# Transposes over 32-bit pairs, and a masked diagonal made by ScalarE, in a recommender tower

**Profile.** The page is one execution under the profiler, slowest core; times in us unless marked ns, Lnnn a source line. Parts: engine busy times, 40 slices in busy tenths (PEclk is TensorE's granted clock), DMA queues, the critical chain, the costliest instruction groups (busy, mean ns, idle before and its releaser), DMA issues.

```text
span 268.8 us, 4110 instructions
## 1 busy us (share of the span) xinstructions
PE 203.2 (76%) x1456; PEld 156.2 (58%) x1472; DVE 208.9 (78%) x265; ACT 154.7 (58%) x314; POOL 139.5 (52%) x132
## 2 busy tenths in 40 slices
PE   0542851574948678797978889897979897999996
PEld 0131530442635446585857667766767676788894
DVE  3796995799999997989898879898986998870100
ACT  2501715565573836676767677775768676873303
POOL 3877777778777888777777787671000000000000
PEclk9965895596797959999999999999999999999999
DMA  7631780100000000000000000000000000000000
GB/s 226 187 77 18 228 326 9 13 9 11 8 6 6 7 10 8 10 7 12 7 9 6 12 6 9 7 11 2 5 0 0 0 2 0 2 0 1 2 0 3
DMA packets 10985, 8.49 MB, mean 32 GB/s; under 512 B 6547, under 2 KB 10003, under 8 KB 10836
## 3 DMA queue, kind: packets, MB, share of 16 engines
q1 hardware_dynamic: 6148, 5.70, 6.8%
q0 software_dynamic: 4096, 1.06, 4.4%
q10 hardware_dynamic: 720, 1.46, 1.7%
HBM read 7.85 MB, written 0.01 MB: 29 GB/s over the span
## 4 chain that ended last, share of the span: by engine, by line
PE 48%; DVE 21%; issue 8%; ACT 5%; DVEq 0%; ACTq 0%
DVE stack L416 11%; PE h_ps L800 8%; PE sums_ps L832 8%; PE h_ps L807 7%; PE h_ps L801 7%; PE h_ps L985 3%; PE top_ps L857 3%; PE outer_ps L789 3%; ACT products_hi L531 3%; DVE one_hot L351 3%; PE top_ps L883 2%; DVE diag L460 2%; DVE parts L407 2%; DVE rest L402 1%; DVE products L431 1%
## 5 line engine op out<-in xcount | busy, mean ns | idle before, releaser
L316 POOL DMA_INDIRECT emb<-table,rows_sb x128 | 139.3, 1089 | 42.7 <-issue 38.4
L442 DVE TENSOR_TENSOR products_lo<-products,products_hi 128x1024 fp32r<-128x1024 f32 x64 | 59.5, 957 | 18.2 <-ACT products_hi L531 18.2
L531 ACT ACTIVATE products_hi<-products 128x1024 fp32r<-128x1024 f32 x64 | 51.8, 839 | 34.2 <-DVE products L431 33.1
L800 PE MATMUL h_ps<-products_hi,w_hi 128*128 128x512 f32 x96 | 45.1, 470 | 1.7 <-ACT products_hi L531 1.5
L431 DVE TENSOR_TENSOR products<-outer_ps,kept 128x1024 f32<-128x1024 f32 x32 | 40.9, 1277 | 6.4 <-ACT kept L531 4.7
L789 PE MATMUL outer_ps<-stack,select_sb 128*128 128x512 bf16 x34 | 12.9, 468 | 36.4 <-DVE stack L416 28.9
L801 PE MATMUL h_ps<-products_hi,w_lo 128*128 128x512 f32 x96 | 40.1, 418 | 0.0
L416 DVE STREAM_TRANSPOSE stack<-parts 128x512 bf16<-128x512 bf16 x16 | 38.2, 2388 | 0.7 <-DVE parts L407 0.2
L531 ACT ACTIVATE sums<-sums_ps 128x320 f32<-128x320 f32 x61 | 26.7, 437 | 15.0 <-PE sums_ps L832 13.9
L857 PE MATMUL top_ps<-sums,w_sb 128*128 128x128 f32 x234 | 31.5, 279 | 4.3 <-ACT hot_sb L531 2.7
L857 PEld LDWEIGHTS top_ps<-sums,w_sb 128*128 128x128 f32 x234 | 29.4, 191 | 4.9 <-issue 4.0
(11 more groups left out here) (103 smaller groups left out, 263.5 us busy)
## 6 DMA issues: line engine op xcount, KB each, us to landing
w_sb<-w SPq DMA_DIRECT2D x1, 2496.0 KB, 11.2
emb<-table,rows_sb POOLq DMA_INDIRECT x128, 2.3
wtop_sb<-wtop SPq DMA_DIRECT2D x2, 512.0 KB, 4.0
parts<-hot_sb SPq DMA_DIRECT2D x48, 7.0 KB
hot_all<-rows_dram SPq DMA_DIRECT2D x1, 672.0 KB, 7.3
sums<-hot_table ACTq DMA_DIRECT2D x1, 464.0 KB, 3.9
sums<-w_ab ACTq DMA_DIRECT2D x1, 448.0 KB, 4.5
sums<-w_ba ACTq DMA_DIRECT2D x1, 448.0 KB, 5.5
```

What stands on the lines that cost most here:

```text
L316: nc.gpsimd.indirect_dma_start(emb[k][:, j, :], None, table, bass.IndirectOffsetOnAxis(ap=rows_sb[:, n, j:j + 1], axis=0),).then_inc(gathe ...
L442: nc.vector.tensor_tensor(products_lo[h][:, tiles, :], products[h][:, tiles, :], products_hi[h][:, tiles, :].bitcast(F32), ALU.subtract).t ...
L531: return nc.scalar.activation(out_, in_, ACT.Copy)
L800: nc.tensor.matmul(h1_ps[:], w0_hi[:, w, :], hi, start=(w == 0), stop=False)
```

**Old kernel.**

- time, median of 3 runs: 271.35 us (271.27 to 271.68)
- the profiled execution's own time: 270.64 us
- its span in the profile: 268.8 us
- granted TensorE clock, mean: 0.917
- TensorE matmuls busy: 203.2 us (76% of the span)
- VectorE busy: 208.9 us (78%)
- ScalarE busy: 154.7 us (58%)
- GpSimd busy: 139.5 us (52%)
- chain that ended last, by engine: TensorE 48%, VectorE 21%, issue 8%, ScalarE 5%

**Task.**

```python
e = jnp.stack([tbl_f[ids[:, f]] for f in range(39)], axis=1)      # 512 x 39 x 16
h = e
for W in (W0, W1):                                                # 128 outputs each
    Wr = W[:, :, 0].reshape(128, 39, h.shape[1])
    h = jnp.einsum('bfd,bqd,hfq->bhd', e, h, Wr)
    outs.append(h)
z = jnp.sum(jnp.concatenate(outs, axis=1), axis=2)
h = jnp.concatenate([z, dense_ctx], axis=1)
h = jnp.maximum(h @ W_top1 + b_top1, 0.0)
h = jnp.maximum(h @ W_top2 + b_top2, 0.0)
y = h @ W_top3
```

**Change tried.** The transpose reads and writes its tiles as 32-bit elements, each a pair of neighbouring bf16 values, in place of single bf16 values. `spread_rows` moves from VectorE, where it was one multiplication of a broadcast row by broadcast masks, to ScalarE, where it is four activations of 128 x 160 with the mask column as the scale. In ScalarE's `step` it stands between the last `keep_sums` and `take_second`.

```diff
             def stack_parts(n, k, first):
...
-                nc.vector.transpose(stack[k % 2][:].rearrange("p b d -> p d b"),
-                                    parts[k % CHUNK_BLOCKS][:].rearrange("p c d -> p d c")) \
+
+                nc.vector.transpose(stack[k % 2][:].bitcast(F32).rearrange("p b d -> p d b"),
+                                    parts[k % CHUNK_BLOCKS][:].bitcast(F32).rearrange("p c d -> p d c")) \
                     .then_inc(stack_ready, 1)
...
-            def spread_rows(n, k):
-
-                dve.wait_ge(rows_done, n + 1)
-                if n > 1:
-                    dve.wait_ge(sums_done, SUMS * (n - 1))
-                rows = emb_rows_ps[:, None, :].broadcast_to([P, PER_TILE, GROUPS * SLOTS])
-                mine = masks_sb[:, 0:PER_TILE, None].broadcast_to([P, PER_TILE, GROUPS * SLOTS])
-                nc.vector.tensor_tensor(diag[k % 2][:], rows, mine, ALU.mult).then_inc(diag_ready, 1)
...
             (VectorE: the calls of spread_rows in the head, early_step and step are gone)
...
+            def spread_rows(n, k):
+
+                act.wait_ge(rows_done, n + 1)
+                if n > 1:
+                    act.wait_ge(sums_done, SUMS * (n - 1))
+                for t in range(PER_TILE):
+                    last = nc.scalar.activation(diag[k % 2][:, t, :], emb_rows_ps, ACT.Copy,
+                                                scale=masks_sb[:, t:t + 1])
+                last.then_inc(diag_ready, 1)
+
...
             (ScalarE, early_step)
                 take_hi(n + 1, 0, False)
+                spread_rows(n + 1, n + 1)
                 keep_hot(TAKEN_OUT[n])
...
             (ScalarE, step)
                 keep_sums(n - 1, k - 1, sums_c, [3])
+                if more:
+                    spread_rows(n + 1, k + 1)
                 if more > 1:
                     take_second(n + 2, k + 2)
                 keep_h1(n, False)
...
             (ScalarE, head)
             take_hi(0, 0, True)
+            spread_rows(0, 0)
             for n in range(EARLY):
```

More of the change, by code:

```diff
@@ L477, in early_step @@
                 take_lo(n + 1, 0, False)
-                spread_rows(n + 1, n + 1)
             def step(n, k, more=2):
@@ L496, in step @@
                     take_rest(n + 2, k + 2, False)
-                if more:
-                    spread_rows(n + 1, k + 1)
                 if more > 1:
@@ L512, in _ @@
             take_lo(0, 0, True)
-            spread_rows(0, 0)
             for n in range(EARLY):
```

**After the run.** The edit saved 5.9% of the run time.

The kernel with the change took 255.52 us, the median of 4 runs (254.43 to 256.57), against 271.38 us for the kernel before: a ratio of 0.941 (95% interval 0.937 to 0.946). The profiled execution has a span of 253.2 us, 15.6 us less than before.

What follows compares the result with a forecast made beforehand. The prediction took a loop through ScalarE, VectorE and TensorE as the bound, VectorE's transpose being its largest piece. Terms of -5 (loops), +2 (dense-layer blocks) and -2.5 (head) made about -5.5 us: 265.8 us, range 260.5 to 269.8 us.

Steps and rivals of the forecast that it cites:

- The transpose closes the loop, and TensorE waits for it.: In blocks from the fourth on, about 12.5 us each, TensorE waits 1.67 us for VectorE's transpose before the outer products.
- The transpose's cost goes with the number of elements or squares, so 2.39 us becomes about 1.2 us.: VectorE's transpose: half as many elements at the same 32-byte stride, a gain of 1.2 us in each loop.
- Four activations on ScalarE take 1.1 to 1.3 us.: The diagonal, made on ScalarE ahead of the second part: four overlapping activations of 160 columns, 1.1 to 1.3 us.
- They put off the second part, and 0.7 us of each loop is given back.: ScalarE's second part starts near 172.7 instead of 171.98, behind the new activations: 0.7 us lost per loop.
- Ten loops gain 0.5 us each, 5 us in all.: Shorter transpose less the ScalarE delay: net about 0.5 us in each of ten loops, 5 us in all.
- In blocks with dense layers the copy of y slips by 1.1 us, 2 us lost in all.: In two blocks the activations precede the copy of y; TensorE's next 12 products slip about 1.1 us, 2 us lost.
- The head gives 2.5 us.: In the head VectorE is nearly full; two shorter transposes and two diagonals fewer may give 2.5 us.
- A transpose that gains by more than half would give 261 us, as ScalarE's copies of h then hold TensorE back.: Case of a transpose gaining more than half: 261 us, with TensorE then held back by ScalarE's copies of h.
- If a 32-bit element costs twice a 16-bit one, the time is about 279 us.: Strongest opposite case: only the 0.7 us ScalarE delay in twelve loops plus 2 us remain, about 279 us.

**Why the prediction was right in direction and wrong in size.**

The main cause of the 15.9 us is the transpose alone. With only the transposes made over 32-bit pairs the kernel took 249.5 us against 271.2 us before (21.6 us faster). With only the diagonal moved to ScalarE it took 279.2 us (8.0 us slower). So the change is one large gain with a loss beside it.

- *The transpose closes the loop, and TensorE waits for it.* Right. Before, TensorE stood idle for 1.67 us ahead of the outer products in a plain block (one in which neither the dense layers run nor VectorE builds `one_hot` columns); after, that wait is gone and the block takes 11.11 us instead of 12.47 us. With the transpose alone TensorE had no wait left there, and the block took 10.78 us.
- *The transpose's cost goes with the number of elements or squares, so 2.39 us becomes about 1.2 us.* This is the step that failed. It measured 0.675 us. Half the elements explain a factor of about 2 (with neighbouring elements on both sides, 512 bf16 elements took 0.86 us and 256 elements of 32 bits 0.39 us). The rest is that strides cost a 16-bit element more than a 32-bit one: the 32-byte strides added 1.52 us to the 512 bf16 elements, 3.0 ns each, and 0.28 to 0.42 us to the 256 elements of 32 bits, 1.1 to 1.6 ns each. For bf16 the write pays nearly all of it: six transposes timed apart gave 2.31 us with a stride on the write alone and 1.04 us with a stride on the read alone. The price per element could not be had from rows in which all transposes had one form; it was taken as constant without a row for 32-bit elements.
- *How much of the miss that step explains.* With the transpose made twice in every block, so that the pair took 1.38 us, the change gave 265.2 us, 9.7 us above the 255.5 us. In proportion, the 0.5 us between 1.2 and 0.68 us is worth about 7 us (an estimate) of the 10.3 us between forecast and result. That 265.2 us comes so near to the forecast of 265.8 us is partly luck, since 1.38 us is more than 1.2 us and other terms of the sum were off too, as follows.
- *Four activations on ScalarE take 1.1 to 1.3 us.* Right: 407 ns each, 1.25 us for the four with their overlap.
- *They put off the second part, and 0.7 us of each loop is given back.* Half right. The second part does start about 0.55 us later, measured from the step before it. But the third part, the step behind it, had waited for the diagonal on VectorE before, and was released from that: it starts 1.25 us after VectorE's `rest` instead of 0.94 us. Only 0.3 us is given back in a plain block, which the kernel with the diagonal alone shows too. A delay has to be followed to the step where the paths meet, and there it counts only beyond what was waited for before.
- *Ten loops gain 0.5 us each, 5 us in all.* Too little: the ten blocks gained 7.3 us, and not evenly. The three with one-hot columns and the one behind them gained 2.90 us together. Of the other six, two gained 1.36 us each, two 0.83 us, and the two behind the dense layers nothing.
- *In blocks with dense layers the copy of y slips by 1.1 us, 2 us lost in all.* The slip is right: TensorE's gap there grew from about 0.6 to 1.69 us. It did not turn into a loss against before, since the shorter transpose gave more: the block took 13.34 us instead of 13.90 us, so 1.1 us was gained in the two. With the transpose alone it took 12.18 us, which shows what the slip and the other ScalarE work cost.
- *The head gives 2.5 us.* Too small: 4.79 us from the first to the third transpose. With the transpose alone this stretch was 3.93 us shorter, with the diagonal alone 0.94 us. In the head VectorE is the engine waited for (before, TensorE waited 10.3 us there for two transposes and 7.1 us for another VectorE instruction), and so the move helped there. The sum also had no term for the block behind the head (0.72 us) and for the stretch from the last transpose to the end (1.68 us).
- *A transpose that gains by more than half would give 261 us, as ScalarE's copies of h then hold TensorE back.* The limit was named rightly: TensorE waits for that copy, 0.17 us in a plain block and 0.77 us in the one ahead of the dense layers. The time was too high by 5.5 us; the head, the blocks with dense layers and the end gave more than had been put down for them.
- *If a 32-bit element costs twice a 16-bit one, the time is about 279 us.* It did not: 2.6 ns an element in the loop against 4.7 ns. The terms named for this case, 0.7 us in twelve loops and 2 us, come to about 282 us and not to 279 us. With the diagonal moved and the transpose as long as before, the kernel took 279.2 us.

The two parts do not add up: -21.6 and +8.0 us against -15.9 us. In the profiled executions, moving the diagonal cost 8.7 us of span beside the long transpose and 5.3 us beside the short one, and the difference lies in two stretches in which the granted clock differed. In the block behind the one-hot columns the move cost 1.93 us in the first case (clock from 1.00 to 0.88) and gained 0.70 us in the second (from 0.79 to 0.88). In the next four blocks it cost 3.97 us (from 1.00 to 0.97) and 2.62 us (1.00 in both). Everywhere else the two cases are within 0.4 us of each other. Why the clock fell in these blocks was not tried.

**What to carry to other kernels.**

If a VectorE transpose moves 16-bit elements with a stride on its write, look whether neighbouring pairs can travel as one 32-bit element: here that was 0.68 us for 2.39 us. Before work is moved off a busy engine, find what stands behind it in the order of the engine that takes it; here the engine with 78% of busy time was the better home for 0.8 us of work, because on the other one it took 1.25 us just ahead of a step of the loop, and moving it alone made the kernel 8.0 us slower. Test the halves of a double change apart: the better half alone was 6 us faster than both.

**What the runs showed of the hardware.**

- A transpose of 128 x 512 bf16 in 32x32 squares took 2.38 us with a 32-byte stride on both sides, 2.31 us with the stride on the write alone, 1.04 us with it on the read alone, and 0.86 us with neighbouring elements. The 128 x 256 32-bit forms took 0.81 us (0.68 us in the loop) with the strides and 0.39 us without.
- With 32-byte strides, 16-bit elements paid nearly all of the price on the write: 1.45 us for 512 elements, against 0.18 us on the read. The Trainium skill (page "Advanced Engine Details and Errata", section "SBUF Cachelines") says that the lines of SBUF are 16 bytes, so that at these strides every element lies on another line. The Trainium skill says in the same section that an access to another line each time is penalised. The trace agrees that strides cost, with 2.38 us against 0.86 us.
- In the kernel with the change, TensorE waited 3.29 us behind the one-hot columns. It then worked for 1.4 us at a granted clock of 1.00 and for some 3.4 us at 0.51, where its matmuls of 512 columns started 0.43 us apart instead of 0.23 us: the lower of its two levels, 1.2 instead of 2.4 GHz. In the kernel before, a wait of 2.70 us at the same place was followed by no fall. With the transpose alone, a wait of 2.47 us there was followed at once by the lower level. So the length of that wait does not by itself tell whether the clock falls.
